# Two-of-eight routing of one transformer layer: scattered row copies, or a sorted list of places and gathers per tile

## The edit

`route` is replaced, for the eight-expert stage, by `sort_rows`. It norms, turns and scores all 64 blocks, does each step of the choice once over 128x512 numbers in place of 16 times over 128x32, and writes the normed rows once, in token order and with both of their weights behind them, by 16 plain DMAs. Places come from one product with the triangular matrix, one with ones, and a scan. The inverse list (which token stands at which place of which tile) comes from products of one-hot matrices: VectorE compares the low part (0 to 127) and the high part (0 to 155) of each place with tables, ScalarE scales the low one by token number (partition and block apart), TensorE sums 256 products of 128x128 by 128x156 in bfloat16. In `run_tiles`, for this stage, the one DMA of a tile's rows becomes four indirect gathers by GpSimd, written out for all 39 tiles, 156 in all; VectorE picks the first or the second weight with three small operations a tile. Places in `results_b`, and the gathers of stage C, are as before. `plan` loses the part that served this stage; stage E is otherwise the same. Allocations of tiles and semaphores are left out of the diff here, as is the removed `route` (shown above).

```diff
-        self.W = C + extra + 1
+        self.W = C + extra + 1 if top == 1 else C + 2
...
-        self.rows = E * self.CAP + self.spare * GT
+        self.rows = E * self.CAP + self.spare * GT if top == 1 else TOK
...
+def sort_rows(m, k, moe):
     nc = m.nc
+    E, NT = moe.E, moe.NT
+    HI = NT * GR
+    STEPS = RT // GR
+    UNITS = 4
+    NB = RT // UNITS
+    sb = lambda n, shape, dt=F32: m.sb(f"sort_{n}", shape, dt)
...
     prefer = sb("prefer", [P, E])
...
+    bank_t, bank_s, bank_r, bank_c, bank_l = k.bank[0:2], k.bank[2], k.bank[3], k.bank[4], k.bank[5]
+
...
     with nc.Block() as block:
         @block.gpsimd
                 nc.gpsimd.iota(t, pattern, base=start, channel_multiplier=per_partition,
                                allow_small_or_imprecise_dtypes=True).then_inc(made, 1)
             nc.gpsimd.memset(before[:, :], 1.0).then_inc(zeroed, 1)
+            nc.gpsimd.memset(carry[:, :, :], 1.0).then_inc(zeroed, 1)
             nc.gpsimd.memset(ones[:, :], 1.0).then_inc(made, 1)
+            nc.gpsimd.memset(first[:, :], 0.0).then_inc(made, 1)
             iota(prefer[:, :], [[-1, E]], E)
+            iota(lo_table[:, :], [[1, P]], 0)
+            iota(hi_table[:, :], [[1, HI]], 0)
+            iota(part[:, :], [[1, 1]], 1, 1)
+            iota(steps_512[:, :], [[GT, STEPS]], 0)
+            iota(tile_no[:, :], [[1, NT]], 0)
+            pool.wait_ge(zeroed, 2)
             nc.gpsimd.affine_select(out=before[:, :], in_=before[:, :], compare_op=ALU.is_gt, fill=0.0, base=0,
                                     pattern=[[1, P]], channel_multiplier=-1).then_inc(made, 1)
+            nc.gpsimd.memset(carry[:, :, 0:1], 0.0).then_inc(made, 1)
+
+        @block.sync
+        def _(sp):
+            sp.wait_ge(weighed, 1)
+            for t in range(NG):
+                sp.dma_start(moe.dram_rows[t * GT:(t + 1) * GT, :].rearrange("(r p) c -> p r c", p=P),
+                             row[:, t * GR:(t + 1) * GR, :]).then_inc(stored, 16)
+            sp.wait_ge(stored, NG * 16)
+
+        @block.tensor
+        def _(pe):
+            def turn(t):
+                pe.wait_ge(normed, t + 1)
+                if t >= 2:
+                    pe.wait_ge(copied, t - 1)
+                for r in range(GR):
+                    last = nc.tensor.transpose(tiles(bank_t[t % 2], r), row[:, t * GR + r, 0:C], k.ident[:, :])
+                last.then_inc(turned, 1)
+
+            def score(t):
+                pe.wait_ge(copied, t + 1)
+                for r in range(GR):
+                    last = nc.tensor.matmul(bank_s[:, (t * GR + r) * E:(t * GR + r + 1) * E],
+                                            tiles(xT[:, t % 2, :], r), k.gate_w[:, :], start=True, stop=True)
+                last.then_inc(scored, 1)
+            for t in range(NG):
+                turn(t)
+                if t >= 1:
+                    score(t - 1)
+            score(NG - 1)
+            pe.wait_ge(made, 10)
+            pe.wait_ge(summed, 1)
+            nc.tensor.matmul(bank_c[:, :], ones[:, :], both[:, :], start=True, stop=True).then_inc(ranked, 1)
+            nc.tensor.matmul(bank_r[:, :], before[:, :], both[:, :], start=True, stop=True).then_inc(ranked, 1)
+            for b in range(NB):
+                pe.wait_ge(hot, 2 * b + 2)
+                pe.wait_ge(valued, b + 1)
+                for i in range(2):
+                    for u in range(UNITS):
+                        out = bank_l[:, i * HI:(i + 1) * HI]
+                        nc.tensor.matmul(out, by_part[:, b % 2, i, u, :], hot_hi[:, b % 2, i, u, :],
+                                         start=b == 0 and i == 0 and u == 0, stop=False, skip_group_check=True)
+                        last = nc.tensor.matmul(out, by_tile[:, b % 2, i, u, :], hot_hi[:, b % 2, i, u, :],
+                                                start=False, stop=b == NB - 1 and u == UNITS - 1,
+                                                skip_group_check=True)
+                last.then_inc(spread, 1)
+
+        @block.scalar
+        def _(act):
+            for t in range(NG):
+                act.wait_ge(turned, t + 1)
+                if t >= 2:
+                    act.wait_ge(scored, t - 1)
+                nc.scalar.copy(xT[:, t % 2, :], bank_t[t % 2][:, :]).then_inc(copied, 1)
+            act.wait_ge(parted, 1)
+            nc.scalar.activation(apart[:, 1, :], apart[:, 0, :], ACT.Exp).then_inc(powered, 1)
+            act.wait_ge(made, 10)
+            for b in range(NB):
+                act.wait_ge(hot, 2 * b + 1)
+                if b >= 2:
+                    act.wait_ge(spread, b - 1)
+                nc.scalar.activation(by_part[:, b % 2, :, :, :], hot_lo[:, b % 2, :, :, :], ACT.Copy, scale=part[:, 0:1])
+                for u in range(UNITS):
+                    last = nc.scalar.activation(by_tile[:, b % 2, :, u, :], hot_lo[:, b % 2, :, u, :], ACT.Copy,
+                                                scale=float(P * (b * UNITS + u)))
+                last.then_inc(valued, 1)
         @block.vector
         def _(dve):
+            v, at = nc.vector, [0]
+
+            def link(ins):
+                at[0] += 1
+                ins.then_inc(steps, 1)
+                dve.wait_ge(steps, at[0])
+
+            def per_expert(a):
+                return a.unsqueeze(2).broadcast_to([P, RT, E])
+
+            def per_tile(a):
+                return a.unsqueeze(1).broadcast_to([P, RT, E])
+
+            def by_row(a):
+                return a.rearrange("p (j e) -> p j e", e=E)
+
+            def by_expert(a):
+                return a.rearrange("p (j e) -> p e j", e=E)
+
+            for t in range(NG):
+                for r in range(GR):
+                    j = t * GR + r
+                    last = v.tensor_scalar(row[:, j, 0:C], k.x[:, j, :], k.mean[:, j:j + 1], k.rstd[:, j:j + 1],
                                            ALU.subtract, ALU.mult)
+                last.then_inc(normed, 1)
+
+            def find(scores, i):
+                link(v.tensor_reduce(best[:, i, :], scores, AX.X, ALU.max))
+                link(v.tensor_tensor(w[:, :, :], scores, per_expert(best[:, i, :]), ALU.is_equal))
+                link(v.tensor_tensor(w[:, :, :], w[:, :, :], per_tile(prefer[:, :]), ALU.mult))
+                link(v.tensor_reduce(narrow[:, :], w[:, :, :], AX.X, ALU.max))
+                link(v.tensor_tensor(pick[:, i, :, :], w[:, :, :], per_expert(narrow[:, :]), ALU.is_equal))
+            dve.wait_ge(made, 10)
+            dve.wait_ge(scored, NG)
+            find(by_row(bank_s[:, :]), 0)
+            link(v.scalar_tensor_tensor(rest[:, :, :], pick[:, 0, :, :], -3e38, by_row(bank_s[:, :]), ALU.mult, ALU.add))
+            find(rest[:, :, :], 1)
+            v.tensor_tensor(by_row(both[:, :]), pick[:, 0, :, :], pick[:, 1, :, :], ALU.add).then_inc(summed, 1)
+
+            v.tensor_tensor(apart[:, 0, :], best[:, 1, :], best[:, 0, :], ALU.subtract).then_inc(parted, 1)
+            dve.wait_ge(ranked, 1)
+            link(v.tensor_copy(counts[:, :, :], by_expert(bank_c[:, :])))
+            link(v.tensor_tensor_scan(passed[:, :, :].rearrange("p e j -> p (e j)"),
+                                      carry[:, :, :].rearrange("p e j -> p (e j)"),
+                                      counts[:, :, :].rearrange("p e j -> p (e j)"), 0.0, ALU.mult, ALU.add))
+            dve.wait_ge(powered, 1)
+            link(v.tensor_scalar(apart[:, 2, :], apart[:, 1, :], 1.0, None, ALU.add))
+            link(v.reciprocal(row[:, :, C], apart[:, 2, :]))
+            v.tensor_tensor(row[:, :, C + 1], row[:, :, C], apart[:, 1, :], ALU.mult).then_inc(weighed, 1)
+            dve.wait_ge(ranked, 2)
+            link(v.tensor_tensor(over[:, :, :], passed[:, :, RT - 1:RT].broadcast_to([P, E, STEPS]),
+                                 steps_512[:, :].unsqueeze(1).broadcast_to([P, E, STEPS]), ALU.is_gt))
+            link(v.tensor_reduce(n[:, :], over[:, :, :], AX.X, ALU.add))
+            for e in range(E):
+                link(v.tensor_tensor(first[:, e + 1:e + 2], first[:, e:e + 1], n[:, e:e + 1], ALU.add))
+            link(v.tensor_scalar(first_row[:, :], first[:, 0:E], float(GT), None, ALU.mult))
+            link(v.tensor_tensor(ge[:, :, :], tile_no[:, :].unsqueeze(2).broadcast_to([1, NT, E]),
+                                 first[0:1, 1:E + 1].unsqueeze(1).broadcast_to([1, NT, E]), ALU.is_ge))
+            link(v.tensor_reduce(te[:, :], ge[:, :, :], AX.X, ALU.add))
+
+            v.tensor_scalar(moe.tile_expert[:, :], te[:, :], float(E - 1), None, ALU.min)
+
+            link(v.tensor_tensor(slots[:, :, :], by_row(bank_r[:, :]), passed[:, :, :].rearrange("p e j -> p j e"), ALU.add))
+            link(v.tensor_tensor(slots2[:, :, :], slots[:, :, :], counts[:, :, :].rearrange("p e j -> p j e"),
+                                 ALU.subtract))
+            link(v.tensor_tensor(slots3[:, :, :], slots2[:, :, :], per_tile(first_row[:, :]), ALU.add))
+            for i in range(2):
```

(159 more changed lines are left out.)

89 lines of the change are left out of this document (1 added, 88 removed).

## The program it belongs to

```python
def _L0_ffn_ref(x, Wg, W1, W2):
    xf = x.reshape(-1, c)                      # 8192 x 128, layer-normed rows
    scores = xf @ Wg                           # 8 scores a row
    topk_scores, topk_idx = jax.lax.top_k(scores, 2)
    topk_probs = jax.nn.softmax(topk_scores, axis=-1)
    combine = jnp.zeros((n, 8)).at[jnp.arange(n)[:, None], topk_idx].set(topk_probs)
    h = jax.nn.silu(jnp.einsum('nc,ech->enh', xf, W1))   # H = 256
    eo = jnp.einsum('enh,ehc->enc', h, W2)
    return jnp.einsum('ne,enc->nc', combine, eo)

x = x + _L0_xattn_ref(_layernorm(x), ...)      # stage A
x = x + _L0_ffn_ref(_layernorm(x), ...)        # stage B, the one that changes
x = x + _L1_xattn_ref(_layernorm(x), ...)      # stage C
x = x + _L1_ffn_ref(_layernorm(x), ...)        # stages D and E
```

## Where the time went without the edit

| what | value |
|---|---|
| time, median of 3 runs | 1594.04 us (1593.13 to 1594.73) |
| the profiled execution: time, span | 1592.1 us, 1590.4 us |
| busy over the span: TensorE, VectorE, ScalarE, GpSimd | 1165.7, 1019.8, 745.4, 599.8 us |
| 128 indirect writes of `route` (L1951), GpSimd busy | 123.2 us |
| 200 to 240 us, in `route`: busy TensorE, VectorE, ScalarE, GpSimd | 12.62, 20.33, 6.04, 30.34 us; granted clock 0.50 |
| 320 to 360 us, from `route` to the tiles | 18.82, 9.63, 10.86, 5.91 us; granted clock 0.63 |
| 400 to 440 us, in the tiles | 38.08, 21.57, 20.60, 0.00 us; granted clock 1.00, DMA share 0.79 |

### One profiled run, no edit

The page is one execution under the profiler, slowest core; times in us unless marked ns, Lnnn a source line. Parts: engine busy times, 40 slices in busy tenths (PEclk is TensorE's granted clock), DMA queues, the critical chain, the costliest instruction groups (busy, mean ns, idle before and its releaser), DMA issues. The chain is left out here.

```text
span 1590.4 us, 32168 instructions
## 1 busy us (share of the span) xinstructions
PE 1165.7 (73%) x9322; PEld 898.5 (56%) x9338; DVE 1019.8 (64%) x3092; ACT 745.4 (47%) x1699; POOL 599.8 (38%) x593
## 2 busy tenths in 40 slices
PE   2995333149995279989985289898989885199995
PEld 2884322138884157766773146555555554188885
DVE  5676655625552367889976268888888875266652
ACT  3662111025553167677762246666656654144441
POOL 2775677710000673444000412243434344124443
PEclk9997555569998579999997689999999996599998
DMA  5111311547775221121000210111111111555550
GB/s 142 40 40 24 66 54 52 98 104 199 199 199 133 58 62 41 42 51 45 15 7 1 60 13 12 15 36 25 35 24 35 25 35 40 159 161 168 161 160 26
DMA packets 154047, 113.78 MB, mean 72 GB/s; under 512 B 31539, under 2 KB 143798, under 8 KB 153974
## 3 DMA queue, kind: packets, MB, share of 16 engines
q1 hardware_dynamic: 140278, 82.57, 21.2%
q0 software_dynamic: 13696, 30.34, 6.3%
HBM read 68.83 MB, written 39.82 MB: 68 GB/s over the span
## 5 line engine op out<-in xcount | busy, mean ns | idle before, releaser
L1075 POOL DMA_INDIRECT c_got<-results_b,c_index x128 | 123.2, 962 | 110.8 <-DVE c_norm_stats L576 69.1
L2234 PE MATMUL bank<-tile_down,tile_hidden 128*128 128x128 f32 x1232 | 162.1, 275 | 0.0
L2234 PEld LDWEIGHTS bank<-tile_down,tile_hidden 128*128 128x128 f32 x1232 | 157.1, 192 | 8.0
L1635 ACT ACTIVATE d_prob<-d_prob 128x512 f32<-128x512 f32 x128 | 80.1, 626 | 151.5 <-DVE d_prob L1353 151.2
L1951 POOL DMA_INDIRECT rows_b<-route_row,route_index x128 | 123.2, 962 | 50.1 <-issue 49.5
L2368 POOL DMA_INDIRECT out_dram<-tile_y,tile_index x76 | 80.7, 1062 | 135.5 <-DVE tile_y L2337 118.1
L1504 PEld LDWEIGHTS bank<-ident,d_prob 128*128 128x128 f32 x512 | 54.5, 142 | 105.5 <-ACT d_prob L1635 64.7
L2220 PE MATMUL bank<-tile_x_rest,tile_w_high 128*128 128x512 f32 x230 | 105.1, 457 | 4.8 <-ACT tile_w_high L2259 4.0
L1504 PE MATMUL bank<-ident,d_prob 128*128 128x128 f32 x512 | 83.9, 287 | 25.8 <-ACT d_probT L1642 25.3
L2347 DVE TENSOR_TENSOR tile_hidden<-tile_silu,bank 128x512 f32<-128x512 f32 x76 | 52.3, 688 | 75.2 <-ACT tile_silu L2284 75.2
L2284 ACT ACTIVATE tile_silu<-bank 128x512 f32<-128x512 f32 x76 | 45.4, 598 | 105.7 <-PE bank L2222 105.7
(11 more groups left out here) (312 smaller groups left out, 3130.4 us busy)
## 6 DMA issues: line engine op xcount, KB each, us to landing
tile_rows<-rows_b SPq DMA_DIRECT2D x39, 260.0 KB, 3.1
results_b<-tile_y SPq DMA_DIRECT2D x39, 256.0 KB, 3.3
tile_rows<-rows_e SPq DMA_DIRECT2D x19, 514.0 KB, 4.0
tile_up<-L_ffn_expert_wv_dram SPq DMA_DIRECT2D x19, 512.0 KB, 3.4
tile_up<-L_ffn_W_dram SPq DMA_DIRECT2D x39, 128.0 KB, 2.5
tile_down<-L_ffn_W_dram SPq DMA_DIRECT2D x39, 128.0 KB, 2.4
tile_down<-L_ffn_expert_proj_dram SPq DMA_DIRECT2D x19, 256.0 KB, 2.8
x_rows<-x_dram SPq DMA_DIRECT2D x8, 512.0 KB, 7.2
```

The source lines that it names most:

```text
L1075: pool.indirect_dma_start(tiles(got[:, b, i, :], r), None, dram["results_b"][:, :], bass.IndirectOffsetOnAxis(ap=index[b][:, i, r:r + 1], ...
L2234: last = nc.tensor.matmul(tiles(bank_y[b], r), tiles(hidden[:, b, j, :], r), down_w[:, q, j, :], start=j == 0 and r == 0, stop=j == NK - 1 ...
```

## Forecast, written ahead of the run

GpSimd's indirect writes were taken to bound the routing and TensorE the tiles; after the change, GpSimd's gathers the tiles. 1594 - 69 (routing) + 53 (tiles) = 1578 us, range 1550 to 1606.

## On the chip

Change in run time: -1.4%.

The changed kernel takes 1573.09 us in the median (1569.67 to 1577.37), the kernel before 1594.38 us in the same comparison: ratio 0.986, 95% interval 0.9828 to 0.9892, 21.3 us less. Every ratio in this document is to the kernel before, run beside the kernel in question. The profiled execution has a span of 1569.7 us, where before had 1590.4. The direction, the time (1578 us forecast) and the range (1550 to 1606) held.

A forecast was written before the change was run, and what follows sets the result against it.

The forecast's parts named there:

- 128 indirect writes set the length of the routing: Routing before the change: it ends when GpSimd has issued 128 writes, 0.96 us each and 0.39 apart; 188 us in all.
- the serial chain that comes in: New routing: scoring, choice passes and one-hot batches in series, with the barrier some 119 us in place of 188.
- The choice and the places: New routing, after scoring: some 30 passes over 512 numbers at about 0.7 us, and smaller steps, 23 us.
- The one-hot batches: New routing, last part: 16 batches through three engines with only two buffers, 3.3 us each, 52 us.
- start and barrier: New routing: what the 119 us hold beyond the 111 us of its parts, 8 us.
- transposes and scores: New routing, first part: 16 groups, 3.0 us each at half clock, perhaps 1.9 once it has risen, about 36 us.
- the limit of the tiles moves to GpSimd: Tiles: 156 gathers, 5.3 us a tile, bound them in place of TensorE's 4.1; 223 us for 169.5, 53 more.
- gathers cost up to 1.36 us: Tiles: each of 156 gathers takes 1.27 to 1.36 us on GpSimd, the price of the indirect DMAs now; 207 us.
- landing and drain: Tiles: the first gather's landing and the same drain as before bring the gathers' 207 us to 223.
- The case against, near 1615 us: Whole kernel: one-hot batches don't overlap (27 us more), gathers take 1.4 us (10 more); chance of slower 0.22.

## Looking back

### Why the prediction was right, and which terms missed

The kernel became 1.4% faster (1594.38 to 1573.09 us, ratio 0.986, 0.9828 to 0.9892) because the routing shrank from 188 to 114.7 us, while the tiles grew from 169.5 to 220.9 us. The main cause on both sides is GpSimd's price for an indirect DMA, 0.96 us of work and 0.3 us before it, 1.27 us each and hardly less for half of the rows. The change removes 128 of them from the routing and puts 156 into the tiles. It wins because the routing lost more by them (10.1 us a group of eight writes, while VectorE's chain took about 7) than the tiles do (5.1 us a tile of four gathers, against 3.6 to 4.1 us of TensorE): 73.3 us less on one side, 51.4 us more on the other.

- **That 128 indirect writes set the length of the routing** is shown. In the kernel before, with half of the writes left out, the routing took 135.6 us in place of 188 and the whole 1537.56 us; the chain of VectorE was then the limit. So 52.4 of the 73.3 us are the writes; the other 20.9 us, between that shortened routing and the new one, come with the wide choice and without the old routing's ends, and weren't separated.
- **That the serial chain that comes in takes 119 us, 69 us less,** held within 4.3 us by errors on both sides: it took 114.7, 73.3 less. The choice and the places were forecast at 23 us and took 23.0 (187.5 to 210.5), in part by luck: there are 21 passes over 512 numbers, 15.7 us, and not some 30, and the smaller steps and gaps take 7.3 us. The one-hot batches were forecast at 3.3 us each and took 2.9, 47 us in place of 52, since VectorE's 1.22 + 1.45 us a batch were almost gapless even with two buffers. For start and barrier the sum had 8 us (119 less 111 for its parts); it was 3.5 us.
- **That transposes and scores take 36 us, as the clock rises,** is the step that failed: they took 41.2 us (146.3 to 187.5). The granted clock stayed at 0.50, the level of 1.2 GHz, though TensorE was busy for 39.3 of 41 us. The price at that clock was off too, the other way. The forecast added 1.09 us of transposes and 1.88 us of scores, which stood apart in the kernel before; back to back a group took 2.45 us in place of 3.0, and at 3.0 us throughout the 16 groups would have taken 48 us. A group of the changed kernel:
```profile
161.01 1.09 PE L1943 MATMUL bank<-ident,sort_row 128*128 128x128 f32 x4
...
161.90 1.71 PE L1949 MATMUL bank<-gate_w,sort_xT 128*128 128x8 f32 x8
...
163.47 1.09 PE L1943 MATMUL bank<-ident,sort_row 128*128 128x128 f32 x4
```

  The Trainium skill (TensorE: Matmul & The Clock Gate, Part 1: The HAM clock gate) says that activity releases the throttle; in this stretch, busy as it was, the trace does not agree.
- **That the limit of the tiles moves to GpSimd** is shown twice. With rows loaded plainly the tiles took 160.8 us and the whole 1511.37; with two gathers in place of four, 159.1 us and 1516.97, GpSimd then waiting 49.9 us. Neither the picking of weights nor the clock (0.95 in the tiles) held them; TensorE was busy for 75% of the time, where 80% was forecast. The Trainium skill (DMA: Bandwidth & Descriptors, SWDGE vs HWDGE vs iDMA) says that code on a GpSimd core computes these descriptors; the trace agrees in that the price sits on GpSimd. How little the price goes by rows is a measurement: 64 rows in place of 128 lowered it only from 968 to 937 ns.
- **That gathers cost up to 1.36 us, 207 us in all, and landing and drain 16 us,** was near in total (220.9 for 223) by two errors that cancel. A gather took 1.27 us with its issue, 198 us in all; its own time was 968 ns in the mean, not the 1062 of the indirect writes of the gated stage E. Behind the last gather it took 22.7 us, because three wholly empty tiles at the end gathered row 0 in all of their 512 places: the last tile turned 10.0 us after GpSimd had finished its last gather. With rows of their own for empty places these were 14.2 and 1.5 us, and the tiles took 212.3 us.
- **The case against, near 1615 us,** needed one-hot batches that don't overlap and gathers of 1.4 us; neither came.

### What to carry to other kernels

Count indirect DMAs by instruction, price them from a row of the same kernel, and compare the sum with the engine that bounds each stage: moving them pays where they bound one stage by more than they will bound the next, and where part of the rows can come by plain loads, the gathers that are left can stay below the limit (two a tile cost the tiles nothing here). Give padding rows of their own to read; a default index of 0 looks free and isn't, above all at the end of a stage, where nothing behind it can catch up. When a stage's scattered writes have hidden a slow chain, time that chain at its own pace before promising all of the writes' time.

### What the runs showed of the hardware

- Indirect reads of one and the same 520 bytes are slow: 0.73 us of DMA engine time a packet in place of 0.14, and 8.3 us a tile of 512 places when all of them read it (323.1 us for 39 tiles, one execution), in place of 5.4 when the empty places had rows of their own (212.3 us). A plain load of 128 KB beside them landed after 10.7 us in place of 2.1. Why one row is slow wasn't tried.
- The price of an indirect DMA on GpSimd hardly goes with its rows: 937 ns for 64, 968 ns for 128.
- A stretch of float32 transposes and 8-column products, busy for 39.3 of 41 us, was granted 0.50 all the time. In the next stretch but one, of 156-column products in bfloat16, the granted clock rose from 0.50 to 1.00 between 215 and 235 us, with TensorE busy for 2.8 to 3.8 us of each 5 up to 230 us, and the mean was 0.66 in two of the next four slices of 5 us. What about the first stretch kept the clock low wasn't tried.
